# First layer's expert sums regrouped over three buffers, two of them read back during the stage

## The edit

Expert 6 moves from buffer 0 to buffer 2. Its tiles (12 and 13) become plain stores, and expert 7's (14 and 15) are added to them, so GpSimd waits until tiles 12 and 13 have landed before it issues tile 14. Buffers 0 and 1 are then complete once tiles 9 and 11 have landed; each is read back whole and added by one VectorE operation over all 16 token tiles. Only buffer 2 is read in quarters at the end. The last hunk adapts the count of a semaphore that the second layer uses again.

```diff
--- before.py
+++ after.py
@@ -473,7 +473,7 @@
         def sum_buffer(j):
 
             e = j // (CAP // P)
-            return 2 if e == E0 - 1 else e % 2
+            return 2 if e >= E0 - 2 else e % 2
 
         def is_tile(j):
             return 0 <= j < NJT[0]
@@ -623,17 +623,14 @@
 
             def sums_in():
 
-                for q in (2, 3):
-                    sp.wait_ge(scattered[q], 48)
-                sp.dma_start(sum_of[1], runs(sums_d[1])).then_inc(odd_back, 16)
-                for q in (0, 1):
+                for n, (qs, done) in enumerate((((0, 1), 48), ((2, 3), 48))):
+                    for q in qs:
+                        sp.wait_ge(scattered[q], done)
+                    sp.dma_start(sum_of[n], runs(sums_d[n])).then_inc((even_back[0], odd_back)[n], 16)
+                for q in range(4):
                     sp.wait_ge(scattered[q], 64)
                 for c in range(4):
                     at = slice(4 * c, 4 * c + 4)
-                    sp.dma_start(sum_of[0][:, at, :], runs(sums_d[0])[:, at, :]).then_inc(even_back[c], 16)
-                    if c == 0:
-                        for q in (2, 3):
-                            sp.wait_ge(scattered[q], 64)
                     sp.dma_start(own_sum[:, at, :], runs(sums_d[2])[:, at, :]).then_inc(own_back[c], 16)
 
             def choices_in():
@@ -767,7 +764,10 @@
                         landed(pool, j - 7, (s - 7) % 4)
                     pool.sem_inc(slot_open)
                     to = bass.IndirectOffsetOnAxis(idx_s[:, q:q + 1], 0)
-                    if 4 <= j - 4 < NJT[0] - 2:
+                    if j == NJT[0] + 2:
+                        landed(pool, NJT[0] - 4, 0)
+                        landed(pool, NJT[0] - 3, 1)
+                    if 4 <= j - 4 < NJT[0] - 4 or j - 4 >= NJT[0] - 2:
                         nc.gpsimd.indirect_dma_start(sums_d[sum_buffer(j - 4)], to, slot, None,
                                                      compute_op=ALU.add).then_inc(here, 16)
                     else:
@@ -2037,8 +2037,6 @@
             def sums_added(c):
 
                 at = slice(4 * c, 4 * c + 4)
-                dve.wait_ge(even_back[c], 16)
-                step(nc.vector.tensor_tensor(X[:, at, :], X[:, at, :], Y[:, at, :], ALU.add))
                 dve.wait_ge(own_back[c], 16)
                 step(nc.vector.tensor_tensor(Y[:, at, :], X[:, at, :], own_sum[:, at, :], ALU.add))
 
@@ -2046,8 +2044,9 @@
 
                 bias_split(slice(3 * P, 4 * P), 7)
                 dve.wait_ge(xs_in[0], 48)
-                dve.wait_ge(odd_back, 16)
-                step(nc.vector.tensor_tensor(X[:, :, :], X[:, :, :], sum_of[1], ALU.add))
+                for n in range(2):
+                    dve.wait_ge((even_back[0], odd_back)[n], 16)
+                    step(nc.vector.tensor_tensor(X[:, :, :], X[:, :, :], sum_of[n], ALU.add))
                 sums_added(0)
                 join_statistics(0)
                 sums_added(1)
@@ -2076,7 +2075,7 @@
                 step(last)
                 for c in range(4):
                     at = slice(4 * c, 4 * c + 4)
-                    dve.wait_ge(even_back[c], 32)
+                    dve.wait_ge(even_back[c], 32 if c == 0 else 16)
                     last = nc.vector.tensor_tensor(X[:, at, :], X[:, at, :], slice_of[2][:, at, :], ALU.add)
                 step(last)
                 for c in range(4):
```

## The computation

```python
route_prob = jax.nn.softmax(xf @ Ws + bs, axis=-1).T
route_vals, routes = jax.lax.top_k(route_prob, k)          # k = 256 of N = 2048, 8 experts
xin = xf[routes]
h = jax.nn.gelu(jnp.einsum('ekd,edf->ekf', xin, W1) + b1[:, None, :])
out = jnp.einsum('ekf,efd->ekd', h, W2) + b2[:, None, :]
out = out * route_vals[..., None]
final = jnp.zeros((N, D), dtype=x.dtype).at[routes.reshape(-1)].add(out.reshape(-1, D))
...
x = _layernorm(x + _L0_ffn_ref(x, ...))                    # first layer's second norm
x = _layernorm(x + _L1_attn_ref(x, ...))                   # second layer's attention
```

## Baseline

| | us |
|---|---|
| median of 3 runs | 702.84 (700.92 to 704.76) |
| the profiled execution, time / span | 699.41 / 697.6 |
| PE busy in the span | 542.4 (78%) |
| DVE busy | 438.0 (63%) |
| ACT busy | 416.1 (60%) |
| POOL busy | 323.3 (46%) |

### One profiled run, no edit

The page is one execution under the profiler, slowest core; times in us unless marked ns, Lnnn a source line. Parts: engine busy times, 40 slices in busy tenths (PEclk is TensorE's granted clock), DMA queues, the critical chain, the costliest instruction groups (busy, mean ns, idle before and its releaser), DMA issues.

```text
span 697.6 us, 16179 instructions
## 1 busy us (share of the span) xinstructions
PE 542.4 (78%) x4934; PEld 378.1 (54%) x4934; DVE 438.0 (63%) x1591; ACT 416.1 (60%) x1111; POOL 323.3 (46%) x429
## 2 busy tenths in 40 slices
PE   4679999995148836899999996878776787859980
PEld 2224444454128734445454465667665686749980
DVE  5578989945853238678899768576544455323257
ACT  2058888863606535388898842566644465458853
POOL 3666576050025856524433345544455544554540
PEclk9569999998559977589999999999999999879995
DMA  6611430021001361760400011111111111110253
GB/s 185 164 48 31 145 106 3 2 46 21 1 20 36 44 154 54 216 179 10 130 2 1 2 47 37 48 39 39 46 45 43 44 32 39 44 41 32 96 163 110
DMA packets 54647, 44.39 MB, mean 64 GB/s; under 512 B 15155, under 2 KB 45123, under 8 KB 54438
## 3 DMA queue, kind: packets, MB, share of 16 engines
q1 hardware_dynamic: 47302, 31.75, 15.6%
q0 software_dynamic: 7264, 11.62, 6.6%
HBM read 29.91 MB, written 11.87 MB: 60 GB/s over the span
## 4 chain that ended last, share of the span: by engine, by line
PE 53%; DVE 14%; ACT 9%; another core or an unknown queue 8%; issue 7%; SPq 3%; POOL 3%; DMA 3%; DVEq 1%; ACTq 0%; POOLq 0%
PE bank L905 9%; PE bank L1316 7%; PE bank L1326 6%; PE bank L888 6%; PE bank L870 5%; ACT queries L1643 3%; PE bank L922 2%; ACT prob L1457 2%; PE bank L1116 2%; DVE W L1957 2%; DVE hit L2163 1%; PE bank L946 1%; POOL sum L771 1%; PE bank L1128 1%
## 5 line engine op out<-in xcount | busy, mean ns | idle before, releaser
L1764 DVE TENSOR_REDUCE mx<-bank 128x2 f32<-128x512 f32 x256 | 163.3, 685 | 36.9 <-PE bank L870 35.1
L1457 ACT ACTIVATE prob<-bank 128x512 f32<-128x512 f32 x256 | 142.1, 601 | 35.1 <-PE bank L888 30.4
L1643 ACT ACTIVATE queries<-bank,prob 128x128 f32<-128x128 f32 x316 | 91.0, 381 | 90.4 <-remote 46.7
L1316 PE MATMUL bank<-keys,prob 128*128 x632 | 93.3, 294 | 15.5 <-ACT keys L1626 11.3
L784 POOL DMA_INDIRECT prob<-xs,idx_g x64 | 61.8, 966 | 75.2 <-DVE idx_g L2168 25.0
L1316 PEld LDWEIGHTS bank<-keys,prob 128*128 128x128 f32 x632 | 82.2, 203 | 21.4 <-issue 20.0
L1326 PE MATMUL bank<-W,queries 128*128 x632 | 90.1, 288 | 2.1 <-issue 2.1
L793 POOL DMA_INDIRECT parts<-augs,idx_s x64 | 63.7, 995 | 46.9 <-DVE augs L2209 23.1
L1326 PEld LDWEIGHTS bank<-W,queries 128*128 128x128 f32 x632 | 81.4, 202 | 6.2 <-issue 3.8
L870 PE MATMUL bank<-keys,queries 32*128 32x256 f16 x512 | 77.9, 293 | 4.2 <-DVE mx L1764 2.0
L905 PE MATMUL bank<-prob,augs 128*32 128x256 f32 x1024 | 78.8, 393 | 0.0
(11 more groups left out here) (296 smaller groups left out, 1056.9 us busy)
## 6 DMA issues: line engine op xcount, KB each, us to landing
W<-in_w SPq DMA_DIRECT2D x48, 256.0 KB, 3.6
sum<-zero SPq DMA_DIRECT2D x3, 1024.0 KB, 9.1
xr<-XT SPq DMA_DIRECT2D x12, 128.0 KB, 2.0
xs<-X SPq DMA_DIRECT2D x2, 768.0 KB, 5.6
prob<-xs,idx_g POOLq DMA_INDIRECT x80
XB<-sum SPq DMA_DIRECT2D x1, 1024.0 KB, 5.4
Y<-sum SPq DMA_DIRECT2D x4, 256.0 KB
W<-sum SPq DMA_DIRECT2D x4, 256.0 KB, 5.3
```

The source lines that it names most:

```text
L1316: last = nc.tensor.matmul(bank[2 + p % 2][:, P * f:P * f + P], wc[:, p % 4, P * f:P * f + P], xsT2[:, bass.ds(at, 1), :], start=True, stop ...
L1457: nc.scalar.activation(prob[:, v % 8, :, :], st_bank(b, v)[:, :], ACT.Exp, scale=SCALE).then_inc(exp_done, 1)
L1643: last = nc.scalar.activation(hid2[:, p % 4, f, :], bank[2 + p % 2][:, P * f:P * f + P], ACT.Gelu, bias=wc[:, p % 4, WB + f:WB + f + 1])
L1764: nc.vector.tensor_reduce(m_at, bank[S1B[u % 2]][:, :].rearrange("p (j k) -> p j k", j=2), AX.X, ALU.max).then_inc(s1_used, 1)
```

## Expected

The prediction took the waits through GpSimd's last indirect stores, landing, read back and VectorE's first additions as bounding the first layer's end, with TensorE waiting: +3.0 - 0.5 = +2.5 us, 705.3 us, range 702.0 to 708.5.

## Measured

Change in run time: +0.47%.

| | before | after |
|---|---|---|
| median of 42 runs, us | 702.23 (695.7 to 706.51) | 705.34 (698.69 to 709.36) |
| ratio, 95% interval | | 1.0047 (1.0029 to 1.0065) |
| span of the profiled execution, us | 697.6 | 699.3 |

The kernel became about 3.3 us slower (0.0047 x 702.23), a little less than half a per cent. The ratio is taken from the fast runs alone, without the few that lie more than 1.5% above the fastest of their kernel; the two medians of all runs differ by 3.1 us.

A forecast was written before the change was run, and what follows sets the result against it.

The forecast's parts named there:

- the last read would go 3.0 us later: End of the first layer's expert stage: tile 15 lands at 259.8, 3.0 us after 256.82, delaying the last slice's read.
- Tile 13's landing: GpSimd's plain store of tile 13, started at about 250.5 beside both 1 MB reads, lands at 253.5.
- From tile 14 to tile 15: On GpSimd, tile 14's add and the step behind it cost 1.9 us, so tile 15 starts at about 255.4.
- Tile 15's landing: Tile 15, now an add, lands 3.4 to 5.3 us after its start, at 259.8 in the middle.
- tile 14 would be held by tile 13's landing: On GpSimd, tile 14's store has to wait until tile 13 has landed, put at 253.5.
- a way to 708.7 us: Even read delays tiles 10 and 11; the later odd read covers tiles 14 and 15; tile 15 starts 257.4, takes 5.3 us.
- an add lands later than a plain store in tile 15's place: Tile 15 as an add lands in 3.4 to 5.3 us; as a plain store before, in 2.6 or less.
- 0.5 us would come back: The last read no longer shares the engines with the even sums: an estimated 0.5 us back.
- VectorE's removed additions give nothing: Removed quarter additions of 0.69 us ran during the last slice's read or lie behind the path, so they give nothing.

## Afterwards

### Why the prediction was right in size and short of one cause

The main cause of the slowdown: the last indirect stores of the first layer's experts go out later. Tiles 14 and 15 are the stores of the last expert, tiles 12 and 13 those of the one before it. After the change the store of tile 14 starts 7.3 us after tile 11's, before 5.75, and as an add takes GpSimd 0.6 us longer, as does tile 15's. The last read back therefore goes 2.95 us later (12.62 against 9.67 us after tile 11's store) and its first quarter is used 3.4 us later; the time rose by 0.47% (0.29 to 0.65), 3.3 us of 702.23. Two waits hold tile 14, and either is enough to delay it. The wait for tiles 12 and 13 to land, put alone into the kernel before, cost 0.79% (0.52 to 1.06), more than in the change because tile 13 is an add there and took 6.1 us to land. A 1 MB read, sent when tile 9 has landed and put alone into the kernel before, cost 0.38% (0.09 to 0.67): tile 11's store then took 6.2 us to land instead of 3.4, and GpSimd starts tile 14's store only when tile 11's has landed.

The changed kernel with one of the two, both or neither taken out gives the same picture. As it is, the last read goes 12.6 us after tile 11's store; with the order and the last adds taken out 13.2, with the even sums' read left out 11.4, with both out 9.3, and then the second layer's first transpose stood within 0.1 us of where it was before the change. The three kernels leave out a part of the sum, so their times (0.37% and 0.42% slower than before, 0.35% faster) weigh less than these distances.

Point by point:

- That the last read would go 3.0 us later: 2.95 us, but by parts that cancel. Tile 13's landing was put 6.35 us after tile 11's store (253.5 against 247.15) and came at 6.57. Tile 14's store was let start in the moment of that landing; 0.75 us passed (256.20 to 256.95), and the same 0.75 in the other kernels with this wait. From tile 14 to tile 15 it was 1.92 us, put at 1.9. Tile 15's landing was put at 4.35 us, the middle of 3.4 to 5.3, and took 3.30. So 1.05 us too much in one term paid for 0.2 and 0.75 too little in two others: the 3.0 us are luck in part.
- That tile 14 would be held by tile 13's landing: right, but not alone. The prediction's sum took the two early reads only as a load that makes tile 13 land later. It overlooked that the slower landing of tiles 10 and 11 is a hold by itself: GpSimd's older wait keeps tile 14 until tile 11 has landed, and ScalarE can't write tile 15's result before, as its results pass through four slots (`yo`) and tile 15 uses tile 11's. Tile 11 landed at 255.96, tile 13 at 256.20. The delay of tiles 10 and 11 stood in the prediction only as a way to 708.7 us, by a later start of the odd sums' read that would slow tiles 14 and 15. That read did start late (6.3 us after tile 11's store, before 3.4), but tile 15 took 3.30 us to land, not 5.3, so that price was not paid in the change. In the kernel before with the early read alone it was paid in part: tile 15's plain store took 3.9 us instead of 2.6 or less.
- That an add lands later than a plain store in tile 15's place: not so here. With the even sums' read left out, tile 15 took 3.4 us from its start to the last read as an add and also as a plain store. The price of an add is GpSimd's 0.6 us.
- That 0.5 us would come back because the last read no longer shares the engines with the even sums: wrong, and the mis-sized term of the sum. The first quarter took 3.73 us in the chain instead of 3.27, 0.46 us more, so the term is +0.5 instead of -0.5, and +2.95 + 0.46 gives the 3.4 us of the trace. Why the quarter takes longer wasn't tried.
- That VectorE's removed additions give nothing: right. The two whole additions ended at 256.7 and 263.3 us, the last slice's first quarter was used at 266.08.

So 705.3 us stands beside a measured 705.34, but with one term of the wrong sign and one cause missing: the loss on the path was forecast as 2.5 us and is 3.4 in the trace, and the measured ratio allows 2.0 to 4.6 us. So close a hit is partly luck: the forecast started from a median of 702.84 over 3 runs, which is 702.23 over 42, and the runs of one kernel lie up to 11 us apart. (The forecast's +2.5 us are 0.36% and not, as it says, just inside half a per cent; the measured 0.47% is.)

By the Trainium skill, "DMA: Bandwidth & Descriptors", section "Queues, rings and completion order", each DMA engine takes turns between the queues that have work for it, a packet at a time. The traces agree in so far as tile 11's store took 6.2, 6.3 and 7.7 us where SyncE's 1 MB read had been sent up to 0.7 us before it, and 3.3 to 4.4 us in the five kernels without such a read; how the turns are taken no run here shows.

What stays open: why tile 11's landing was 6.3 us in one profile and 7.7 in another with the same read beside it (in the second the read itself took 7.8 us to VectorE's addition and not 5.4, and each is one execution); what the 0.75 us between a landing and the next store are; and why leaving out four experts' sums and both causes made the kernel 0.35% faster than before.

### What to carry to other kernels

Grouping partial sums so that more can be read back early won nothing here, as the stores that were still to come depended on what was then in flight. Ask of every read moved forward which stores it runs beside, and which buffers and which later stores wait for those; and of every two stores newly put into one buffer, whether a landing now stands between them at the end of the stage, where nothing covers it. When two waits end within 0.3 us, taking one away shows little (here 1.2 us of 2.95 came back with the one, nothing with the other): take both away, and put each alone into the kernel before.

### What the runs showed of the hardware

- An indirect store that adds, 128 rows of 128 fp32 values, took 3.3 to 4.4 us from start to landing beside other stores alone (tile 11 in five kernels: 3.38, 4.22, 3.30, 4.41, 4.22), and 5.3, 6.1, 6.2, 6.3 and 7.7 us when a 1 MB read was sent within 0.7 us of its start. In the last of these the engines were mostly idle in its last 3 us, so a mean DMA share says little of when a store is complete. An add that started 2.9 us after such a read was sent took 3.3 us.
- After 4.3 and 5.3 us of idling, GpSimd's first plain store took 2.10 and 2.15 us instead of 0.97; after 1.7 us of idling it took 0.99. After 2.0 and 3.0 us of idling an add took 1.61 us, little more than its 1.55. The cause wasn't tried.
- In four kernels 0.75 us passed between the landing that GpSimd waited for and the start of its next store (256.20 to 256.95 with the change); without a wait its stores follow each other by 0.30 us.
- The last read's first quarter was used 2.8 to 3.4 us after its issue in the three kernels that alternate quarters of two buffers (3.37, 3.00, 2.81) and 3.6 to 3.9 us in the five that send four quarters of one buffer in a row (3.83, 3.80, 3.86, 3.81, 3.58). Why was not tried.
